# The last 64 channels of the second image moved behind its middle channels in a two-image convolution kernel

## The chip, the cores and the metric

The kernel runs on all 8 cores of one Trainium2 chip. Every core computes two images of its own, and the cores exchange nothing. The metric is the device time in microseconds of the slowest core.

On each core the engines work side by side: TensorE (PE) multiplies matrices, VectorE (DVE) and ScalarE (ACT) work element by element, GpSimd (POOL) does a few steps and issues some DMAs, and SyncE (SP) issues all loads and stores. Each engine works off its own list in order, and semaphores make it wait for others.

## The reference

`x` has 16 images of 256 channels and 128 x 128 pixels, in f32. Two layers follow each other, each of the form "group norm, then a function, then add to x":

```python
# layer 0
x = x + _L0_conv_ref(_gn(x), ...)   # 64 channels: Haar transform, 3x3 depthwise, inverse Haar;
                                    # the other 192 pass; then batch norm (constants) and silu
# layer 1
x = x + _L1_conv_ref(_gn(x), ...)   # W = softplus(P) * mask + eps * eye; einsum('oi,bihw->bohw', W, x)

def _gn(v, G=32, eps=1e-5):         # mean and variance of each group of 8 channels of one image
    m = jnp.mean(g, axis=(2, 3, 4), keepdims=True)
    s = jnp.var(g, axis=(2, 3, 4), keepdims=True)
    return ((g - m) / jnp.sqrt(s + eps)).reshape(v.shape)
```

So each image needs the statistics of x per channel group before any silu, and the statistics of the result of layer 0 per channel group before the 256 x 256 product. Each of the two is a point at which all pixels of a group must have been seen.

## The kernel before, in words

The 256 channels of an image are cut into three parts: A (the first 64, which are convolved), D (the last 64) and C (the 128 in the middle). A and D have 64 channels, so two halves of the image lie on the 128 lanes; they have 8 chunks of 512 KB each, and C has 16. A chunk lives in one slot of the on-chip memory.

For image 0 the steps are: load, statistics (`stats`, on DVE from `bn`, with one small matmul that sums over lanes), the factors from them (`scales`), `silu` on ACT, the sum x + silu (`add` on DVE, or `copy`, a DMA issued by POOL that adds while it writes), the squares of the sum (`square`, on ACT or DVE), then the second statistics (`stats2_ad` for A and D together, `stats2_c` for C, each with a small matmul), the matrix with the norm folded in (`weights_ad`, `weights_c`, on DVE), the sums for the bias (`bias_sums`), and 32 outputs. Output `e` of image `n` is one 128 x 1024 tile in PSUM: `product_t` adds A and D (8 records of 64 rows in the trace for image 0), `product_c` adds C (4 records of 128 rows). Where both stand together the order table says `result`. `empty` moves the tile from PSUM to a stage buffer (on ACT or DVE), `store` writes it to memory. There are three PSUM tiles and three stage buffers, so output e needs `empty` of e - 3, and that `empty` needs the `store` of an earlier output to have landed.

Image 1 does the same, beside the products of image 0. Its data comes into slots that become free: 8 chunks of A and 2 more have slots of their own (`SPARE`), 3 more take the room of the Haar transform when the convolutions are over (`conv_done`), and the last 19 chunks (the list `LATE`) take the slots that image 0's products have read. A `load` of `LATE` waits on SP for `mm_done`, the count of finished outputs, in steps of four: three chunks wait for 4, then four each for 8, 12, 16 and 20. For image 1 each product is made of three (L555 to L567): ACT rounds a pair of chunks (`high`), DVE takes the rest (`low`), and PE multiplies the pieces, 12 records for a `product_t` and 6 for a `product_c`.

The order of the steps on each engine is written out by hand as a table (`ACT_ORDER`, `DVE_ORDER`, `PE_ORDER`, `POOL_ORDER`, `SP_ORDER`, L85 to L149). No scheduler changes it; an engine whose next step is not ready waits, and everything behind it on that engine waits too. Image 1's silus share three buffers in turn (`SILU_UNITS`): the fourth silu waits until the first one's sum is written, and, where DVE squares that sum, until the square is done too.

The lines that matter below: SP's `load` L449 to L457 and `store` L459 to L462; PE's small matmuls L518 (`stats`), L523 (`stats2_ad`), L528 (`stats2_c`), L534 (`bias_sums`), and the products L543 (`product_t`) and L551 (`product_c`); ACT's silu L678, square L702, `high` L723, `empty` L731; DVE's `bn` L865, `add` L984, `stats2` L1003 to L1014, `weights` L1034 to L1094, `empty` L1106; POOL's `copy` L781.

Of the kernel before, what the change touches and what calls it, by code (L numbers as in the profile page):

```python
# [20 lines left out]
P = 128  # L21
# [36 lines left out]
EARLY_D = HAAR_SLOT - SPARE - POS  # L58
AFTER_CONV = EARLY_D + SLOTS - HAAR_SLOT


def slot_tables():
# [5 lines left out]
    late = [(D, q) for q in reversed(range(AFTER_CONV, POS))] + [(C, k) for k in range(PLACES)]  # L68
    left = freed[MORE_STAGES:]
    d[1] = [SPARE + POS + q for q in range(AFTER_CONV)] + left[:POS - AFTER_CONV][::-1]  # L70
    c[1] = left[POS - AFTER_CONV:len(late)]
# [6 lines left out]
def steps(text):  # L78
# [9 lines left out]
    silu_c0 5 6, square_c0 0, silu_c0 2, square_c0 3, silu_c0 7, square_c0 1 5 2, empty0 0 1 2 3, silu_a1 0 1 2  # L88
    3, empty0 5, silu_a1 4 5, empty0 7 8, silu_d1 0 5, empty0 9, square_a1 5, silu_d1 7, empty0 10, silu_d1 6,
    square_a1 4, silu_d1 2, square_a1 3, silu_a1 6, silu_d1 1, empty0 12, square_d1 1, empty0 15, silu_d1 4,  # L90
    square_a1 0, square_d1 5, empty0 16, square_d1 0, empty0 17, square_d1 2, silu_d1 3, square_a1 2, silu_a1 7,
    empty0 19, square_a1 1, square_d1 7 3, square_a1 7, empty0 20, square_a1 6, empty0 21, square_d1 4, empty0
    22, silu_c1 0 9 1 5 8 7 4 2, square_c1 0 8, high1 0, silu_c1 13 14 6, square_c1 2, silu_c1 10, square_c1 5,
    silu_c1 12, square_c1 9, silu_c1 3, square_c1 7, high1 1, silu_c1 11, empty0 28, silu_c1 15, square_c1 12 10
    1 6, high1 2, empty0 30 31, high1 3, empty1 1, high1 4, empty1 2, high1 5 6, empty1 3, high1 7, empty1 4,
    high1 8, empty1 5, high1 9 10 11, empty1 7 8, high1 12 13, empty1 9 10, high1 14 15 16, empty1 13, high1 17,
    empty1 15, high1 18 19, empty1 16, high1 20 21 22 23, empty1 19 20, high1 24 25, empty1 22, high1 26 27,
    empty1 24, high1 28 29, empty1 25, high1 30, empty1 26, high1 31, empty1 28 29 30 31
# [3 lines left out]
    setup0 0, haar0 0, bn_a0 2, haar0 1 2, bn_a0 3, haar0 3, raw_weights0 0, bn_a0 0 6 1, haar0 4, bn_a0 7 5 4,  # L102
# [1117 lines left out]
```

## Time and profile before

| | |
|---|---|
| median of 3 runs | 343.47 us (343.09 to 344.0) |
| the profiled execution's own time | 344.45 us |
| its span, slowest core (core 3) | 342.6 us |
| spans of the eight cores | 333.8 to 342.6 us |
| PE busy | 301.4 us, 88% |
| DVE busy | 264.0 us, 77% |
| ACT busy | 227.5 us, 66% |

The span is the time from the first to the last instruction of the core; the 1.85 us between it and the execution's own time lie around it. Image 0's first complete products begin at 119.65 us. Image 0's products fill most of the next 124 us, image 1's most of the rest, and the last product ends at 338.34 us.

To read the profile: a busy share is an average over the whole span, so a stage is judged by the waits in it. In the timeline each row is a run of like instructions on one engine with its start, its length, the source line and the count; a number in square brackets is the time that the engine stood idle before it, and what ended that. The granted clock is the share of PE's full rate of 2.4 GHz.

### The profile page before, as it was taken

The page shows a single profiled execution, that of the slowest core. Times are in us where ns is not written, and L with a number is a line of the kernel's source. Part 1 is how long each engine was busy: PE and PEld are TensorE (multiplying, and loading weights), DVE is VectorE, ACT ScalarE, POOL GpSimd, SP SyncE. Part 2 cuts the span into 40 slices and gives each one's busy share as a digit, 9 for nine tenths or more (in the row PEclk, how much of TensorE's full clock was granted, in tenths as well). Part 3 has the DMA queues.
Part 4 walks back from the last instruction along what each step waited for, and adds up shares of the span by engine and source line. Part 5 has one row for each costly group of instructions (what it writes and reads, how often), then busy time and mean ns, then how long its engine had stood idle before and what let it go on. Part 6 is the DMA issues. An engine that isn't in the chain of part 4 may idle for free.

```text
span 342.6 us, 3618 instructions; the slowest of 8 cores (333.8 to 342.6 us)
## 1 busy us (share of the span) xinstructions
PE 301.4 (88%) x1180; PEld 159.9 (47%) x1180; DVE 264.0 (77%) x503; ACT 227.5 (66%) x300; POOL 38.9 (11%) x44
## 2 busy tenths in 40 slices
PE   0198989639799899799999979999699999999994
PEld 0043434214344444244444323434477787777773
DVE  5798999999988995987679879999744645574640
ACT  4007996967999039629949869999646673634643
POOL 1362002465310000000000000122000000000000
PEclk9999999969989999899999998999899999999998
DMA  7999999982886736668879782989533543535354
GB/s 188 308 335 331 354 310 329 339 257 53 168 168 122 234 135 147 283 176 317 289 277 350 224 331 90 235 248 211 199 123 127 232 194 141 227 126 235 152 228 184
DMA packets 21155, 76.90 MB, mean 224 GB/s; under 512 B 2320, under 2 KB 3344, under 8 KB 20496
## 3 DMA queue, kind: packets, MB, share of 16 engines
q1 hardware_dynamic: 19552, 68.28, 56.4%
q0 software_dynamic: 1584, 8.39, 12.4%
q8 instruction: 9, 0.15, 0.2%
q14 instruction: 10, 0.08, 0.1%
HBM read 34.58 MB, written 33.55 MB: 199 GB/s over the span
## 4 chain that ended last, share of the span: by engine, by line
PE 56%; DVE 20%; DMA 13%; issue 5%; ACT 2%; POOL 1%; SPq 1%; ACTq 0%; DVEq 0%; POOLq 0%
PE mm L551 23%; PE mm L543 22%; DVE bnst L865 7%; DMA xs_all<-in_x 5%; PE mm L512 5%; DMA xs_all<-silu 5%; PE bias_scratch L492 4%; DMA out_x<-stage 3%; DVE xs_all L984 2%; DVE small_values L817 2%; ACT silu L678 2%; DVE xs_all L938 1%; DVE silu L990 1%; SPq L457 1%; PE bias_scratch L534 1%
## 5 line engine op out<-in xcount | busy, mean ns | idle before, releaser
L865 DVE BATCH_NORM_STATS2 bnst<-xs_all 128x6 f32<-128x512 f32 x100 | 62.1, 682 | 7.6 <-DMA xs_all<-in_x 7.5
L512 PE MATMUL mm<-xs_all,lhs 128*128 128x512 f32 x96 | 48.3, 658 | 17.6 <-DVE xs_all L938 17.6
L543 PE MATMUL mm<-xs_all,lhs 64*128 64x512 f32 x256 | 60.4, 612 | 0.8 <-ACT stage L731 0.6
L1085 DVE TENSOR_TENSOR parts<-xs_all,parts 128x1024 fp32r<-128x1024 f32 x32 | 38.4, 1221 | 20.8 <-ACT parts L723 20.6
L731 ACT ACTIVATE stage<-mm,small_values 128x1024 f32<-128x1024 f32 x26 | 28.8, 1108 | 32.7 <-PE mm L551 24.5
L702 ACT ACTIVATE junk<-xs_all 128x1024 fp8e4<-128x1024 f32 (+1 forms) x37 | 49.1, 1326 | 1.9 <-DVE xs_all L984 0.7
L543 PE MATMUL mm<-parts 64*128 64x512 f32 x384 | 48.8, 405 | 0.2 <-ACT xs_all L731 0.2
L551 PE MATMUL mm<-parts 128*128 128x512 f32 x192 | 46.5, 396 | 0.0
L723 ACT ACTIVATE parts<-xs_all 128x1024 fp32r<-128x1024 f32 x32 | 32.8, 1052 | 20.3 <-PE mm L551 13.9
L543 PEld LDWEIGHTS mm<-parts 64*128 64x128 f32 x384 | 36.9, 190 | 11.3 <-issue 2.1
L543 PEld LDWEIGHTS mm<-xs_all,lhs 64*128 64x128 f32 x256 | 24.0, 192 | 35.4 <-issue 33.0
L551 PEld LDWEIGHTS mm<-parts 128*128 128x128 f32 x192 | 35.3, 188 | 10.3 <-issue 2.5
L512 PEld LDWEIGHTS mm<-xs_all,lhs 128*128 128x128 f32 x96 | 19.7, 211 | 41.9 <-issue 41.9
L551 PE MATMUL mm<-xs_all,lhs 128*128 128x512 f32 x80 | 36.8, 610 | 2.1 <-DVE stage L1106 2.1
L1106 DVE TENSOR_SCALAR stage<-mm,small_values 128x1024 f32<-128x1024 f32 x18 | 23.1, 1283 | 18.4 <-PE mm L543 8.8
L678 ACT ACTIVATE silu<-xs_all,small_values 128x1024 f32<-128x1024 f32 (+1 forms) x26 | 33.7, 1296 | 3.5 <-DVE small_values L920 1.1
L731 ACT ACTIVATE xs_all<-mm,small_values 128x1024 f32<-128x1024 f32 x16 | 17.7, 1109 | 21.3 <-PE mm L551 13.7
L984 DVE TENSOR_TENSOR xs_all<-xs_all,silu 128x1024 f32<-128x1024 f32 (+1 forms) x19 | 24.0, 1277 | 3.7 <-ACT silu L678 3.7
L551 PEld LDWEIGHTS mm<-xs_all,lhs 128*128 128x128 f32 x80 | 14.6, 190 | 21.7 <-issue 18.8
L551 PE MATMUL mm<-last_c,lhs 128*128 128x512 f32 x48 | 24.4, 644 | 0.0
L512 PE MATMUL mm<-xs_all,u 128*128 128x512 f32 x48 | 21.9, 592 | 0.0
L694 ACT ACTIVATE junk<-xs_all 128x1024 fp8e4<-128x1024 f32 x8 | 8.4, 1056 | 19.9 <-DMA xs_all<-in_x 19.4
(129 smaller groups left out, 296.8 us busy)
## 6 DMA issues: line engine op xcount, KB each, us to landing
xs_all<-in_x SPq DMA_DIRECT2D x58, 512.0 KB, 13.0
out_x<-stage SPq DMA_DIRECT2D x44, 512.0 KB, 3.1
out_x<-xs_all SPq DMA_DIRECT2D x20, 512.0 KB, 2.8
last_c<-in_x SPq DMA_DIRECT2D x6, 512.0 KB, 19.5
xs_all<-stage POOLq DMA_DIRECT2D x3, 1024.0 KB, 7.0
xs_all<-silu POOLq DMA_DIRECT2D x6, 512.0 KB, 5.2
xs_all<-silu POOLq DMA_DIRECT2D x1, 1024.0 KB, 7.0
last_c<-silu POOLq DMA_DIRECT2D x1, 1024.0 KB, 7.0
```

The costliest lines, as they stand in the source:

```text
L492: last = pe.matmul(sums_bank(part), grp_half, chunk_of(part, 0, q)[:, h * HALF:(h + 1) * HALF], start=(of[0][2], 0) == (q, h), stop=(of[-1 ...
L512: last = pe.matmul(conv_bank(pb), tap_matrix(tap), cpad[:, pb * BROWS + dy:pb * BROWS + dy + BROWS, dx:dx + QW], start=tap == 0, stop=tap ...
L543: last = pe.matmul(buffer[:, a * HALF:(a + 1) * HALF], lhs_of[lanes, 1 + i, m * P:(m + 1) * P], chunk[lanes, :], start=first and i == 0, s ...
L551: last = pe.matmul(buffer[:, a * HALF:(a + 1) * HALF], lhs_of[:, 0, m * P:(m + 1) * P], chunk, start=first, stop=last_of_unit)
L678: act.activation(silu_unit(name, n, q), tile_of(part, n, q), ACT.Silu, scale=pas_s[:, n, part:part + 1], bias=pas_b[:, n, part:part + 1], ...
L702: act.activation(junk[:, 0:GRAIN[n] * CHUNK], x1, ACT.Square, saturate=False, accum_out=squares[:, n, column:column + 1]).then_inc(squared ...
L723: act.activation(in_two(high_tile(j)), halves(LAST, j)[0], ACT.Identity).then_inc(high_ready, 1)
L731: act.activation(stage_buffer(at), mm[at % RING][:, :], ACT.Identity, bias=bias[:, n, e % 2:e % 2 + 1]).then_inc(emptied_act, 1)
L865: last = dve.bn_stats(bnst[:, row + h, :], chunk_of(part, n, q)[:, h * HALF:(h + 1) * HALF])
L984: dve.tensor_tensor(x1, x1, silu_unit(name, n, k), ALU.add).then_inc(added_dve, 1)
L1085: dve.tensor_tensor(in_two(low_tile(j)), halves(LAST, j)[0], in_two(high_tile(j)), ALU.subtract) \
L1106: dve.tensor_scalar(stage_buffer(at), mm[at % RING][:, :], bias[:, n, e % 2:e % 2 + 1], None, ALU.add) \
```

## The change

Image 1's parts are loaded in another order. Before, D took the slots that are free first and C the late ones; now C is loaded in A's wake and D comes last. The 19 late chunks are now C 5 to 15 and then D in the order of `LATE_D`, behind the same gates (three chunks behind 4 outputs, four behind each of 8, 12, 16 and 20). The tables of all engines are written anew from the first product on; ahead of it `haar1 3` and `add_a0 3` trade places on DVE, two of image 1's `bn_a` trade places, and the loads of D that stood there are loads of C.

With that come smaller edits. The semaphore that told PE of both matrices is split in two, so that C's can come first. `bn_d` of image 1 has a buffer of its own, in the unused half of a scratch tile of ACT, and waits once for image 0's squares. `weights_c` of image 1 waits for image 0's bias sums, as `weights_ad` did. POOL's copies of image 1 are 8 (C 2, 8, 7, D 0, 3, 2, 4, 1) where they were 6 (C 7, 2, 6, 12, 3, 11). DVE squares 5 tiles of image 1 where it squared 7, and ACT the rest. The setup of DVE is split into two steps that still follow each other, and a step `warm` is written that no table calls.

```diff
-EARLY_D = HAAR_SLOT - SPARE - POS
-AFTER_CONV = EARLY_D + SLOTS - HAAR_SLOT
+EARLY_C = HAAR_SLOT - SPARE - POS
+AFTER_CONV = EARLY_C + SLOTS - HAAR_SLOT
+LATE_D = (0, 4, 5, 6, 1, 7, 2, 3)
...
-    late = [(D, q) for q in reversed(range(AFTER_CONV, POS))] + [(C, k) for k in range(PLACES)]
+    late = [(C, q) for q in range(AFTER_CONV, PLACES)] + [(D, q) for q in LATE_D]
     left = freed[MORE_STAGES:]
-    d[1] = [SPARE + POS + q for q in range(AFTER_CONV)] + left[:POS - AFTER_CONV][::-1]
-    c[1] = left[POS - AFTER_CONV:len(late)]
+    left[:2] = left[1::-1]
+    c[1] = [SPARE + POS + q for q in range(AFTER_CONV)] + left[:PLACES - AFTER_CONV]
+    d[1] = [left[late.index((D, q))] for q in range(POS)]
...
 POOL_ORDER = steps("""
     vertical0 0 2 4 5 6 7, vertical1 0, copy_d0 3, vertical1 1 2 3 4 5, copy_c0 3 4, vertical1 6, copy_c0 5 2,
-    copy_c1 7 2 6 12 3 11
+    copy_c1 2 8 7, copy_d1 0 3 2 4 1
 """)
...
+            bnst_d = after_pairs.enter_context(nc.sbuf_tensor("bnst_d", [P, 2 * POS, 6], F32))
...
-                if n and part == D and EARLY_D <= q < AFTER_CONV:
+                if n and part == C and EARLY_C <= q < AFTER_CONV:
...
-                if e == 0:
-                    pe.wait_ge(lhs_ready, 2 * n + 1)
+                if ("ad", n) not in weights_seen:
+                    pe.wait_ge(lhs_ad_ready, n + 1)
+                    weights_seen.add(("ad", n))
...
+                if n and part == D and row == 0:
+
+                    dve.wait_ge(squared_act, max(through(SQUARES_ACT, *t) for t in SQUARES_ACT if t[1] == 0))
...
             def weights_c(n):
                 wait_statistics("weights_c", n, 0)
                 less = roots(n, 4, C, 1)
+                if n:
+
+                    dve.wait_ge(bias_mm, n)
```

PE, before, in image 0's last ten outputs and the start of image 1's. `scratch` is where the small matmuls of the statistics write (L518 is `stats` of C here, L523 `stats2_ad`, L528 `stats2_c`), `parts` are image 1's pieces, and one matmul of image 0 here is two records in the trace.

```order
L551 MATMUL mm<-last_c,lhs 128x512 x2
L518 MATMUL scratch<-small_values,cn 128x2
L551 MATMUL mm<-last_c,lhs 128x512 x2
L543 MATMUL mm<-xs_all,lhs 128x512 x4
L523 MATMUL scratch<-small_values,cn 128x4
...
L543 MATMUL mm<-parts 128x512 x12
L551 MATMUL mm<-last_c,lhs 128x512 x2
L528 MATMUL scratch<-small_values,cn 128x2
L543 MATMUL mm<-parts 128x512 x24
L534 MATMUL bias_scratch<-small_values,wt 128x1 x6
L551 MATMUL mm<-parts 128x512 x24
```

PE, now, at the same place: the same matmuls are L527 (`stats`, of D here), L537 (`stats2_c`), L532 (`stats2_ad`), L543 (`bias_sums`), L552 (`product_t`) and L560 (`product_c`).

```order
L527 MATMUL scratch<-small_values,cn 128x2
L560 MATMUL mm<-last_c,lhs 128x512 x4
L552 MATMUL mm<-xs_all,lhs 128x512 x4
...
L537 MATMUL scratch<-small_values,cn 128x2
L560 MATMUL mm<-last_c,lhs 128x512 x2
L552 MATMUL mm<-xs_all,lhs 128x512 x8
L560 MATMUL mm<-last_c,lhs 128x512 x4
L560 MATMUL mm<-parts 128x512 x6
L532 MATMUL scratch<-small_values,cn 128x4
L560 MATMUL mm<-parts 128x512 x6
L552 MATMUL mm<-xs_all,lhs 128x512 x4
L543 MATMUL bias_scratch<-small_values,wt 128x1 x6
L552 MATMUL mm<-parts 128x512 x48
```

The statistics of C, which stood nine outputs ahead of image 0's end, are now that of D; C's moved to the middle of image 0 (behind 15 `product_t`), `stats2_c` comes three outputs ahead of the end and `stats2_ad` last, with two `product_c` of image 1 around it, which need C's matrix alone.

SP, before, from the first stores of image 0 on:

```order
L462 DMA out_x<-stage 128x1024 [waits emptied_act] x2
L457 DMA xs_all<-in_x 128x1024 [waits mm_done] x3
L462 DMA out_x<-stage 128x1024 [waits emptied_act] x2
L462 DMA out_x<-stage 128x1024 [waits emptied_dve]
L462 DMA out_x<-stage 128x1024 [waits emptied_act]
L457 DMA xs_all<-in_x 128x1024 [waits mm_done]
```

SP, now, from the same stores on:

```order
L465 DMA out_x<-stage 128x1024 [waits emptied_act] x2
L460 DMA xs_all<-in_x 128x1024 [waits mm_done]
L465 DMA out_x<-stage 128x1024 [waits emptied_act]
L460 DMA xs_all<-in_x 128x1024 [waits mm_done]
L465 DMA out_x<-stage 128x1024 [waits emptied_dve]
L460 DMA xs_all<-in_x 128x1024 [waits mm_done]
L465 DMA out_x<-stage 128x1024 [waits emptied_dve]
```

The third store stands behind one load of the first gate where it stood behind three, and the fourth behind two.

## Rows read from the trace of the kernel before

**Rows 1.** The page, parts 1 and 2: engines' busy time, and PE's granted clock by slices.

```profile
PE 301.4 (88%) x1180; PEld 159.9 (47%) x1180; DVE 264.0 (77%) x503; ACT 227.5 (66%) x300; POOL 38.9 (11%) x44
PEclk9999999969989999899999998999899999999998
```

**Rows 2.** Timeline, PE: start, length, line, operation, count, idle before and its end.

```profile
119.65 7.11 PE L551 MATMUL mm<-xs_all,lhs 128*128 128x512 f32 x16
126.81 7.14 PE L543 MATMUL mm<-xs_all,lhs 64*128 64x512 f32 x32
...
141.36 2.64 PE L551 MATMUL mm<-xs_all,lhs 128*128 128x512 f32 x4 [2.07 <-DVE stage L1106]
143.93 8.13 PE L543 MATMUL mm<-xs_all,lhs 64*128 64x512 f32 x32
...
203.39 0.38 PE L518 MATMUL scratch<-small_values,cn 128*128 128x2 f32 x2 [2.17 <-DVE small_values L878]
...
244.00 0.38 PE L528 MATMUL scratch<-small_values,cn 128*128 128x2 f32 x2 [3.01 <-DVE small_values L1014]
244.55 4.61 PE L543 MATMUL mm<-parts 64*128 64x512 f32 x24 [0.17 <-ACT xs_all L731]
249.09 1.50 PE L534 MATMUL bias_scratch<-small_values,wt 128*128 128x1 f32 x12
...
333.94 4.40 PE L551 MATMUL mm<-parts 128*128 128x512 f32 x18
```

**Rows 3.** Stretches: busy times, granted clock (third from the right), DMA share, GB/s.

```profile
140.00:150.00 10.00, 8.64 (x28) 3.51 (x30) 9.95 (x15) 6.20 (x10) 0.00 (x0) 0.83 0.44 127
```

**Rows 4.** Timeline, SP: loads behind the gates of 4 and of 12 outputs.

```profile
128.83 1.29 SPq L457 DMA_DIRECT2D xs_all<-in_x  x3
...
161.49 3.09 SPq L457 DMA_DIRECT2D xs_all<-in_x  x4
```

**Rows 5.** The chain that ended last: start, length, what (DMA from issue to landing).

```profile
130.16 9.76 DMA out_x<-stage
...
189.75 0.34 SPq L457
...
190.61 8.87 DMA xs_all<-in_x
199.50 2.54 DVE bnst L865 x4
```

**Rows 6.** Timeline, DVE: first and last of image 1's `stats2_ad`, then of `weights_ad`.

```profile
206.19 0.16 DVE L1003 TENSOR_REDUCE small_values<-x_sums 128x1 f32<-128x8 f32 x1
...
207.16 0.15 DVE L1014 TENSOR_SCALAR small_values<-small_values 128x1 f32<-128x1 f32 x1
...
229.89 0.15 DVE L1034 TENSOR_SCALAR small_values<-scratch 128x2 f32<-128x2 f32 x1
...
234.34 0.69 DVE L1094 TENSOR_TENSOR parts<-lhs,parts 128x512 fp32r<-128x512 f32 x1
```

**Rows 7.** Timeline, ACT: image 1's first silu of C, squares, an `empty`.

```profile
206.31 1.24 ACT L678 ACTIVATE silu<-xs_all,small_values 128x1024 f32<-128x1024 f32 x1 [1.09 <-DVE small_values L920]
...
224.08 1.04 ACT L702 ACTIVATE junk<-xs_all 128x1024 fp8e4<-128x1024 f32 x1
...
240.45 1.06 ACT L702 ACTIVATE junk<-xs_all 128x1024 fp8e4<-128x1024 f32 x1
...
244.40 1.11 ACT L731 ACTIVATE stage<-mm,small_values 128x1024 f32<-128x1024 f32 x1
```

**Rows 8.** Timelines of POOL and ACT: a copy's issue, and the silu that waited for it.

```profile
216.80 0.86 POOL L781 DMA_DIRECT2D xs_all<-silu  x1 [1.82 <-ACT silu L678]
222.84 1.24 ACT L678 ACTIVATE silu<-xs_all,small_values 128x1024 f32<-128x1024 f32 x1 [0.72 <-DMA xs_all<-silu]
```

**Rows 9.** Timeline, PE of core 4, the shortest core: the first gate, and after `stats2_c`.

```profile
131.44 7.28 PE L551 MATMUL mm<-xs_all,lhs 128*128 128x512 f32 x16
...
237.24 3.02 PE L543 MATMUL mm<-parts 64*128 64x512 f32 x24 [0.17 <-ACT xs_all L731]
```

More of the change, by code:

```diff
@@ L485, in _, with warm @@
             pe.wait_ge(params_in, 16)
+            def warm(k):
+                if k == 0:
+                    pe.wait_ge(haar_done, 1)
+                pe.matmul(scratch[:, P:HALF], eye, cn[:, 0:HALF - P], start=True, stop=True)
             def sums(part, q):
@@ L567, in split_products @@
                 return last
+            weights_seen = set()
             def wait_bank(n, e):
@@ L593, in product_c @@
                     wait_bank(n, e)
-                if e == 0:
-                    pe.wait_ge(lhs_ready, 2 * n + 2)
+                if ("c", n) not in weights_seen:
+                    pe.wait_ge(lhs_c_ready, n + 1)
+                    weights_seen.add(("c", n))
                 if n == LAST:
@@ L604, in _ @@
                     conv(n, k)
+                elif step == "warm":
+                    warm(k)
                 elif step.startswith("sums"):
@@ L857, in made_weights, with bn_rows @@
                 last.then_inc(weights_made, 1)
-            bn_at = (0, 2 * POS, 0)
+            def bn_rows(part, n):
+                if n and part == D:
+                    return bnst_d
+                return bnst[:, 2 * POS:, :] if part == D else bnst
             def bn(part, n, q):
-                row = bn_at[part] + 2 * BNS["adc"[part], n].index(("bn_" + "adc"[part], n, q))
+                row = 2 * BNS["adc"[part], n].index(("bn_" + "adc"[part], n, q))
+                to = bn_rows(part, n)
+                if n and part == D and row == 0:
+                    dve.wait_ge(squared_act, max(through(SQUARES_ACT, *t) for t in SQUARES_ACT if t[1] == 0))
                 dve.wait_ge(x_in[n][part][q], 16)
                 for h in range(2):
-                    last = dve.bn_stats(bnst[:, row + h, :], chunk_of(part, n, q)[:, h * HALF:(h + 1) * HALF])
+                    last = dve.bn_stats(to[:, row + h, :], chunk_of(part, n, q)[:, h * HALF:(h + 1) * HALF])
                 last.then_inc(dve_step, 1)
@@ L1062, in weights_ad @@
                     last = split_weights(slice(1, 3))
-                last.then_inc(lhs_ready, 1)
+                last.then_inc(lhs_ad_ready, 1)
             def weights_c(n):
@@ L1076, in weights_c @@
                     last = split_weights(slice(0, 1))
-                last.then_inc(lhs_ready, 1)
+                last.then_inc(lhs_c_ready, 1)
             def low_part(j):
@@ L1132, in _ @@
                 elif step == "setup":
-                    setup()
+                    (folded_taps if k else folded_norm)()
                 elif step == "raw_weights":
```

97 lines of the change are left out of this document (49 added, 48 removed).

## The prediction

> **What bounds the kernel now.** I read the page first: PE is busy 88% of the span, DVE 77%, ACT 66%, and PE's granted clock dips in a few slices [rows 1]. PE is the bound as a mean, so what can be won is what PE loses between its products. For that I read PE's timeline from the first complete products at 119.65 us on [rows 2]. There 16 records (four `product_c`) take 7.11 us and 32 records (four `product_t`) 7.14 us, so either product costs 1.78 us. From 119.65 to `stats2_c` of image 1 at 244.00 PE does 29 `product_t` and 32 `product_c` of image 0 and one `product_t` of image 1 (half of 3.02 us [rows 9]): 61 x 1.78 + 1.5 = 110.1 us of work in 124.4 us. So 14 us are lost, and three waits name 7.25 us of it: 2.07 (an `empty` on DVE), 2.17 (the statistics of C) and 3.01 (`stats2_c`) [rows 2]. Part of the rest is clock. After the first wait the products take 2.64 and 8.13 us where 1.78 and 7.14 are usual, 1.9 us more, and the stretch around it was granted 0.83, so part of it ran at the lower level of 1.2 GHz [rows 2, 3]. From 244.55 on PE hardly waits.
>
> What ends the waits comes next. The first goes back to the third store, which landed 9.76 us after its issue with three loads ahead of it [rows 4, 5]. The second is the last four loads of C: their gate of 20 outputs opens at 189.75, the last `bn` begins at 199.50, and PE gets the statistics at 203.39, 13.6 us after the gate [rows 2, 5]. The third is what C's statistics release: 16 silus, their sums and squares, nearly all of ACT's time from 206.31 to 241.5 [rows 7]. C, the larger part, comes last, and its work stands between the last load and image 1's second matrix.
>
> **The change, part by part.** What stands ahead of the first product is the same work: two swaps on DVE, one setup cut in two halves that follow each other, loads of C in the places of loads of D. I cost it at nothing and keep 119.65. The split semaphore, the wait of `bn_d` for image 0's squares (all ahead of ACT's first `empty` in its order) and that of `weights_c` for image 0's bias sums are met long before; nothing queues behind them. `warm` is never called.
>
> *The gates.* C now waits for 4, 8 and 12 outputs, D for 16 and 20. The 12th output now comes after 12 `product_c` and 9 `product_t`: 119.65 + 21 x 1.78 = 157.0, with the small matmul 157.3; it was 161.49 [rows 4], the first wait included.
>
> *The first wait.* The gate of 4 now opens 1.7 us later (two `product_t` are drawn ahead of the fourth `product_c`), but the third store has one load ahead, not three. If it landed after 9.76 us again, at about 141.0, `empty` (1.2) would end at 142.2, and PE, which wants the tile at 119.65 + 11 x 1.78 = 139.3 or a little later, would lose 2.7, with the clock's 1.9 some 4.6. If half the queue meant half the time, it would lose nothing. Core 4 loses nothing here even in the old order [rows 9]. I take 1.5. Gate of 12: 158.8.
>
> *The statistics of C.* Four loads behind a gate, `bn`, aggregate: 13.6 us as before, so 172.4. PE stands at that matmul at 119.65 + 28 x 1.78 + 1.5 = 171.0 and waits 1.4. If DVE comes late with the ten `bn` in a row that stand here, this grows one for one; two of them took 2.54 us [rows 5]. ACT's first silu follows 2.9 us later (203.39 to 206.31), at 175.3.
>
> *ACT's queue.* From there to the last square that `stats2_ad` needs ACT has 24 silus, 19 squares, 4 `empty` and 2 `high`: 24 x 1.24 + 19 x 1.04 + 6 x 1.11 = 56.2 us [rows 7]. Before, the queue of the same kind was 16, 10, 1 and 2, 33.6 us by the same rows, and took 35.2, a factor of 1.048 for waits. So 58.9 us, to 234.2. PE's own waits don't lengthen it unless an `empty` in it is late.
>
> *Where D goes.* Its last four loads wait for the 20th output, at 119.65 + 38 x 1.78 = 187.3, with 2.9 us of waits 190.2. With 13.6 and 2.9 more D's silus could begin at 206.7. ACT's queue reaches the first at 175.3 + 1.048 x (16 x 1.24 + 9 x 1.04 + 3 x 1.11) = 209.4. So D's loads are covered by C's silus, with 2.7 us to spare; past that every microsecond counts in full.
>
> *Copies and squares.* Two more copies (POOL 0.86 us each, on an idle engine), two fewer squares on DVE and two more on ACT, which are in the sum. A copy holds its silu buffer some 6 us (issue 216.80, the silu that waited for it 222.84 [rows 8]).
>
> *A rule of the Trainium skill on that.* The row has 6.0 us for 512 KB. DMA: Bandwidth & Descriptors, section "Anatomy of one DMA — SWDGE (gpsimd) path", puts such a DMA at about 2 us plus its bytes by 436 GB/s, an estimate of 3.2 us; the trace doesn't agree. With it the buffers would come free earlier, and the sum would be that of the third rival.
>
> *The second matrix.* `stats2_c` falls 11.7 us ahead of the queue's end, at about 223, while PE could be there at 220.5: a wait of 2 to 3 us, but three outputs of image 0 and one `product_c` of image 1 (11 us with the clock's loss) then fill PE until `stats2_ad`. That one comes 1.1 us after the last square (first to last step at 206.19 and 207.16 [rows 6]), takes 0.4 on PE, and `weights_ad` takes 5.1 (229.89 to 235.03 [rows 6]): 240.8. Beside these lie one `product_c` of image 1, the last `product_t` of image 0 and the bias sums, 1.5 + 1.8 + 1.5 = 4.8 us, if the clock is full. At half rate they would overrun by 2 us at most. Core 3 lost 1.6 us after its wait of 3.01 (4.61 for 24 records, where core 4 took 3.02 [rows 2, 9]). I take 1.0. Image 1's first `product_t` begins at 241.8.
>
> *A second rule.* TensorE: Matmul & The Clock Gate in the Trainium skill, "Part 1: The HAM clock gate", says that an idle array is dropped to half rate until it has been busy again. Core 3's rows agree, core 4's at the same wait don't. By the rule alone the overrun would be the full 2.0, and the sum 1.0 higher.
>
> *The rest.* From 244.55 to the last product's end at 338.34 are 93.8 us [rows 2]. Of it go the bias sums (1.5), the clock's loss (1.6) and two `product_c` (4.40 for three, so 2.9), now done; one `product_t` (1.5) comes back: 89.3 us. PE did not wait there, and I cost the new order in it at nothing; its cover is three PSUM tiles. 241.8 + 89.3 = 331.1. Behind it the last `empty` and stores keep 342.6 - 338.34 = 4.3: span 335.4. With 1.85 around it 337.2, against the execution's own 344.45: 7.2 us less. That execution lay 1.0 above the median; on the median 343.47 it is **336.3**.
>
> **The rivals.** *1. Slower: the copies set the end.* D's silus share three buffers. On one of them C 7's copy must land before D 7, D 2's before D 1, and D 1's before the last square: three copies in a row. I took 6.0 us each, within the factor. At the 9.76 that a DMA behind others took here [rows 5] each would cost 3.8 more, 11.3 in all; about 1 of it lies beside queued work. That is +10: 346.5. It decides from 8.7 us a copy on. Against it: all loads are over by then, so only stores compete.
>
> *2. No change.* The same mechanism at 8 to 8.7 us, or D's loads 10 us late: within 1 us of 343.5.
>
> *3. The copies are quick and the queue has no waits:* 58.9 becomes 56.2: 333.6.
>
> *4. The early wait stays in full,* 4.6 for 1.5: 339.4, and up to 342 if the queue's factor doubles too.
>
> *5. The change does more than that:* PE alone bounds. Without waits PE reaches image 1's first `product_t` at 119.65 + 61 x 1.78 + 2.9 + 1.5 = 232.6, which gives 327. ACT's sum of 56 us speaks against it.
>
> **How the numbers follow.** Forecast 0.59, rival 1 0.09, rival 2 0.08, rival 3 0.07, rival 4 0.14, rival 5 0.03. A measurement can tell 0.3%, 1.0 us, from no change, so below 342.4 is faster: 0.59 + 0.07 + 0.14 + 0.03 = 0.83; the same 0.08; slower 0.09. Bounds: no early loss (-1.5), no waits in the queue (-2.7), no clock loss (-1.0) give 331.1; the early loss in full (+3.1), twice the waits (+2.7) and the clock's 2.0 (+1.0) give 343.1, so I take 331 to 342.5.
>
> **What would show it.** Right: the statistics of C on PE near 172 us, ACT almost without gaps from 175 to 234, `stats2_ad` the last statistics and near 235, image 1's first `product_t` near 242, and PE full from there. Wrong: the third store landing as late as before; DVE still in `bn` after the last load of C; ACT waiting for DMAs in D's silus; or PE waiting for an `empty` in image 1.

## The result and the profile after

The changed kernel takes **337.69 us** (median, 337.42 to 338.24), beside 343.61 us for the kernel before on the same chip (343.09 to 344.0): a ratio of 0.985, 95% interval 0.9818 to 0.9883. The forecast was 336.3 us, range 331.0 to 342.5. The profiled execution took 338.24 us with a span of 336.4 on core 4; the eight spans run from 329.7 to 336.4 us. Four of the runs on record, of before and of two experiments, lie in a slower state (346 to 374 us), and the medians and ratios below leave them out.

The page of the kernel after, parts 1 and 2, which answers to [rows 1]:

```profile
PE 297.8 (89%) x1180; PEld 157.9 (47%) x1180; DVE 268.5 (80%) x506; ACT 221.5 (66%) x295; POOL 38.8 (12%) x46
PEclk9999999958999999999999999999899999999999
```

PE does the same 1180 matmuls in 3.6 us less busy time, and the row of the clock has fewer dips: part of the gain is clock that is no longer lost behind waits. The timeline of PE on core 4, the slowest (start, length, line, operation, count, and in brackets the idle time before and what ended it), answers to [rows 2]:

```profile
117.03 5.40 PE L560 MATMUL mm<-xs_all,lhs 128*128 128x512 f32 x12
...
135.49 3.70 PE L560 MATMUL mm<-xs_all,lhs 128*128 128x512 f32 x8
139.12 5.42 PE L552 MATMUL mm<-xs_all,lhs 64*128 64x512 f32 x24
144.47 7.13 PE L560 MATMUL mm<-xs_all,lhs 128*128 128x512 f32 x16
151.53 5.42 PE L552 MATMUL mm<-xs_all,lhs 64*128 64x512 f32 x24
...
169.70 0.38 PE L527 MATMUL scratch<-small_values,cn 128*128 128x2 f32 x2 [1.65 <-DVE small_values L903]
...
204.83 0.38 PE L527 MATMUL scratch<-small_values,cn 128*128 128x2 f32 x2 [0.99 <-DVE small_values L903]
...
210.60 1.98 PE L560 MATMUL mm<-last_c,lhs 128*128 128x512 f32 x4
212.52 3.70 PE L552 MATMUL mm<-xs_all,lhs 64*128 64x512 f32 x16
...
221.87 0.38 PE L537 MATMUL scratch<-small_values,cn 128*128 128x2 f32 x2
...
230.47 1.98 PE L560 MATMUL mm<-last_c,lhs 128*128 128x512 f32 x4 [0.85 <-ACT stage L746]
...
235.21 0.38 PE L532 MATMUL scratch<-small_values,cn 128*128 128x4 f32 x2 [1.36 <-DVE small_values L1039]
...
240.83 7.35 PE L552 MATMUL mm<-parts 64*128 64x512 f32 x48 [0.39 <-DVE parts L1122]
...
329.12 3.04 PE L560 MATMUL mm<-parts 128*128 128x512 f32 x12
```

Between 118 and 168 us PE shows no wait; the first wait of before, 2.07 us and the slow products behind it, is gone. The other waits stand in new places, and none is as long as the three of before: 1.65 for C's statistics, 0.99 for D's, 0.85 for an `empty`, 1.36 for `stats2_ad`, 0.39 for the weights, and three of 0.67, 0.26 and 0.49 that are not shown. The statistics L537 (`stats2_c`), which cost 3.01 before, cost nothing. But the sum behind 160 us, 6.7 us, is not smaller than that of core 3 before, 5.9: between the two slowest cores the waits fall by the first one alone, and the means below show more.

Of the other engines on core 4, DVE's `empty` of output 4, and SP's loads behind 12 and 20 outputs, answering to [rows 4, 5]:

```profile
135.52 1.28 DVE L1134 TENSOR_SCALAR stage<-mm,small_values 128x1024 f32<-128x1024 f32 x1 [0.87 <-DMA out_x<-stage]
```

```profile
155.28 2.12 SPq L460 DMA_DIRECT2D xs_all<-in_x  x4
...
189.06 4.68 SPq L460 DMA_DIRECT2D xs_all<-in_x  x4
```

And ACT's timeline, answering to [rows 7, 8]: the first silu of C, two later ones that waited for a sum on DVE, the first of D, the last of D, and the last square.

```profile
172.62 1.24 ACT L693 ACTIVATE silu<-xs_all,small_values 128x1024 f32<-128x1024 f32 x1 [1.98 <-DVE small_values L945]
...
181.64 1.24 ACT L693 ACTIVATE silu<-xs_all,small_values 128x1024 f32<-128x1024 f32 x1 [0.57 <-DVE xs_all L1009]
...
185.10 1.24 ACT L693 ACTIVATE silu<-xs_all,small_values 128x1024 f32<-128x1024 f32 x1 [0.91 <-DVE xs_all L1009]
...
208.38 1.24 ACT L693 ACTIVATE silu<-xs_all,small_values 128x1024 f32<-128x1024 f32 x1 [0.71 <-DVE small_values L945]
...
226.10 1.24 ACT L693 ACTIVATE silu<-xs_all,small_values 128x1024 f32<-128x1024 f32 x1 [1.45 <-DMA xs_all<-silu]
...
232.79 1.06 ACT L717 ACTIVATE junk<-xs_all 128x1024 fp8e4<-128x1024 f32 x1
```

`empty` 4 still waits for its store, but it is done at 136.8, ahead of the product that wants the tile: that is the `product_c` of output 7, the second four of the eight records from 135.49 on, which begins at 137.3 by an estimate from half of their 3.70 us. So the first wait is gone with half a microsecond to spare. ACT is nearly full from 172.62 on. Its waits are 0.57, 0.91 and 0.39 us (1.87 in all) for sums on DVE that hold a silu buffer, 0.71 for D's factors and 1.45 for the landing of a copy.

One core of each trace is a thin base, since the cores of one kernel differ by 3 to 9 us in their spans. As means over the eight cores, from PE's timelines: PE's waits between 118 and 160 us fall from 1.08 to 0.00 us and those after 160 from 6.20 to 4.43, and the end of the last product comes at 328.75 instead of 334.32. From image 0's bias sums to that end, the stretch that the change rewrites, it is 212.98 instead of 217.54 us, 4.6 less. Of these 2.9 are waits; most of the other 1.7 is clock, to judge by the median of the granted clock over the cores, 0.982 after 0.972.

### The profile page after: what moved, and what is told of

Its sections match the earlier page's. It is cut to its first block, busy times and chain, and to the rows that moved or that the text cites. A ratio compares the mean times of both kernels' runs of the same rounds, so it can differ in the third digit from the quotient of the medians.

```text
span 336.4 us, 3622 instructions; the slowest of 8 cores (329.7 to 336.4 us)
## 1 busy us (share of the span) xinstructions
PE 297.8 (89%) x1180; PEld 157.9 (47%) x1180; DVE 268.5 (80%) x506; ACT 221.5 (66%) x295; POOL 38.8 (12%) x46
## 4 chain that ended last, share of the span: by engine, by line
PE 46%; DVE 25%; DMA 13%; ACT 6%; issue 5%; POOL 2%; SPq 1%; ACTq 0%; DVEq 0%; POOLq 0%
PE mm L552 18%; PE mm L560 18%; DMA xs_all<-in_x 10%; DVE bnst L890 7%; PE mm L521 5%; PE bias_scratch L501 4%; DVE xs_all L1009 3%; ACT junk L717 2%; DVE small_values L832 2%; ACT silu L693 2%; DMA xs_all<-silu 2%; DMA out_x<-stage 2%; DVE bnst_d L890 1%; DVE xs_all L963 1%; SPq L460 1%
## 5 line engine op out<-in xcount | busy, mean ns | idle before, releaser
L521 PE MATMUL mm<-xs_all,lhs 128*128 128x512 f32 x96 | 47.0, 642 | 16.8 <-DVE xs_all L963 16.8
L552 PE MATMUL mm<-xs_all,lhs 64*128 64x512 f32 x256 | 60.1, 604 | 1.1 <-ACT xs_all L746 0.7
L890 DVE BATCH_NORM_STATS2 bnst<-xs_all 128x6 f32<-128x512 f32 x84 | 51.8, 678 | 6.5 <-DMA xs_all<-in_x 6.5
L738 ACT ACTIVATE parts<-xs_all 128x1024 fp32r<-128x1024 f32 x32 | 32.5, 1052 | 31.2 <-PE mm L560 20.4
L717 ACT ACTIVATE junk<-xs_all 128x1024 fp8e4<-128x1024 f32 (+1 forms) x39 | 51.2, 1312 | 2.1 <-DVE xs_all L1009 0.4
L552 PE MATMUL mm<-parts 64*128 64x512 f32 x384 | 48.4, 404 | 0.9 <-DVE parts L1113 0.5
L746 ACT ACTIVATE stage<-mm,small_values 128x1024 f32<-128x1024 f32 x24 | 26.6, 1107 | 32.4 <-PE mm L560 13.1
L560 PE MATMUL mm<-parts 128*128 128x512 f32 x192 | 47.2, 399 | 0.0
L552 PEld LDWEIGHTS mm<-parts 64*128 64x128 f32 x384 | 36.8, 190 | 11.6 <-issue 2.7
L560 PEld LDWEIGHTS mm<-parts 128*128 128x128 f32 x192 | 35.3, 188 | 10.8 <-issue 2.3
L552 PEld LDWEIGHTS mm<-xs_all,lhs 64*128 64x128 f32 x256 | 23.1, 186 | 34.4 <-issue 29.4
L560 PE MATMUL mm<-xs_all,lhs 128*128 128x512 f32 x80 | 36.3, 601 | 0.0
L1134 DVE TENSOR_SCALAR stage<-mm,small_values 128x1024 f32<-128x1024 f32 x20 | 25.5, 1278 | 4.9 <-DMA out_x<-stage 3.2
L560 PEld LDWEIGHTS mm<-xs_all,lhs 128*128 128x128 f32 x80 | 14.6, 190 | 20.3 <-issue 19.6
L560 PE MATMUL mm<-last_c,lhs 128*128 128x512 f32 x48 | 23.2, 613 | 0.8 <-ACT stage L746 0.8
L796 POOL DMA_DIRECT2D xs_all<-silu x9 | 7.8, 868 | 119.9 <-ACT silu L693 119.6
L1009 DVE TENSOR_TENSOR xs_all<-xs_all,silu 128x1024 f32<-128x1024 f32 (+1 forms) x17 | 21.4, 1278 | 0.2 <-ACT silu L693 0.2
```

What stands on the lines that cost most here:

```text
L521: last = pe.matmul(conv_bank(pb), tap_matrix(tap), cpad[:, pb * BROWS + dy:pb * BROWS + dy + BROWS, dx:dx + QW], start=tap == 0, stop=tap ...
L552: last = pe.matmul(buffer[:, a * HALF:(a + 1) * HALF], lhs_of[lanes, 1 + i, m * P:(m + 1) * P], chunk[lanes, :], start=first and i == 0, s ...
L560: last = pe.matmul(buffer[:, a * HALF:(a + 1) * HALF], lhs_of[:, 0, m * P:(m + 1) * P], chunk, start=first, stop=last_of_unit)
L717: act.activation(junk[:, 0:GRAIN[n] * CHUNK], x1, ACT.Square, saturate=False, accum_out=squares[:, n, column:column + 1]).then_inc(squared ...
L738: act.activation(in_two(high_tile(j)), halves(LAST, j)[0], ACT.Identity).then_inc(high_ready, 1)
L746: act.activation(stage_buffer(at), mm[at % RING][:, :], ACT.Identity, bias=bias[:, n, e % 2:e % 2 + 1]).then_inc(emptied_act, 1)
```

## The experiments

Two theories stood at the start: that of the prediction (the late order gives most of the gain, through ACT's queue; the first wait is a smaller term), and that small moves at the start give it. Times are medians; ratios are to the kernel before, measured beside each on the same chip (342.7 to 343.1 us). A difference from after is one of medians unless it is said to be one of ratios, and carries the differences between chips: before's own median was 343.61 beside after.

### The start: the swap on DVE

The trace of after starts its first complete products earlier (117.03 against 119.65). Of the small edits ahead of them the swap on DVE was tried. First it was undone in the kernel after, then made in the kernel before:

```diff
-haar1 2, scales0 2, add_a0 3, haar1 3 4,
+haar1 2, scales0 2, haar1 3, add_a0 3, haar1 4,
```

> The changed kernel with one small move ahead of the first product undone (DVE's haar1 3 again ahead of add_a0 3). Theory: the swap was no matter of nothing. In the changed profile all cores start the first complete products within 115.3 to 116.6 us (bias sums of image 0), before it was 115.9 to 118.3, and the three late cores of before were those where PE stood idle for 1.9 to 2.1 us ahead of image 1's second convolution pair and lost 1.7 us of clock behind it. Undone, two or three cores should show that again and the time should be 338.2 to 339.7. Rival: the late cores were chance, and all of the gain is the order of C and D: 337.3 to 338.1.

```diff
-haar1 2, scales0 2, haar1 3, add_a0 3,
-haar1 4, add_a0 2,
+haar1 2, scales0 2, add_a0 3,
+haar1 3 4, add_a0 2,
```

> The kernel before with the swap on DVE alone (add_a0 3 ahead of haar1 3). Theory: the cores that start late (117.4 to 118.3 us) start by 116.6, PE's idle time ahead of the convolutions stays under 1.3 us and costs no clock, and the slowest core gains 0.5 to 2 us: 341.6 to 343.1. Rival (chance): 343.2 to 344.0.

Undone: 337.86 us, 0.9873 (0.9853 to 0.9894), and image 0's bias sums start at 115.3 to 116.7 us on the cores, as in after (115.3 to 116.6). Made in before: 341.74, 0.9976 (0.9958 to 0.9995), bias sums at 114.9 to 117.3, where the one trace of before has 115.8 to 118.3. So the swap is worth nothing in the one kernel and about 0.8 us (0.2 to 1.4 by the interval) in the other. As means over the cores the bias sums start at 116.1 to 116.8 us in the three traces that have all of the old start (before and two kernels below), and at 115.6 to 116.3 in the nine that have all of the new one. So of the 2.6 us by which core 4 starts earlier than core 3 did about half a microsecond may be the change, by the swap or by the other small edits there, which were not tried; the rest is a difference between cores and executions.

### The first wait: stores between loads

SP's new order puts stores between the three loads of the first gate. Undone in after:

```diff
-load_c1 6, store0 2, load_c1 5, store0 3, load_c1 7, store0 4 5,
+load_c1 6 5 7, store0 2 3 4 5,
```

> The changed kernel with the three loads of the first gate (C 6, 5, 7) again ahead of the third store. Theory: the first wait comes back: the third store lands about 3 us later on the slow cores, PE waits 1 to 2.7 us for the empty of output 4 and loses up to 1.9 us of clock, and the gate of 12 outputs and with it all of the later chain moves by as much: 339 to 341. Rival: C's loads land earlier for it, which gives back what the store loses, or the later queue absorbs it: 337.3 to 338.1.

340.86 us, 0.9959 (0.9935 to 0.9983): **3.2 us slower than after**, 3.7 by the ratios. PE and then DVE, timelines of this kernel on core 6, its slowest:

```profile
140.78 3.17 PE L560 MATMUL mm<-xs_all,lhs 128*128 128x512 f32 x4 [2.85 <-DVE stage L1134]
```

```profile
139.45 1.28 DVE L1134 TENSOR_SCALAR stage<-mm,small_values 128x1024 f32<-128x1024 f32 x1 [4.34 <-DMA out_x<-stage]
```

The store behind three loads holds `empty` 4 for 4.34 us, PE waits 2.85 (1.4 to 3.1 on the cores), and its next four records take 3.17 where 1.98 is usual: wait and clock together, as in [rows 2]. In the new kernel this one line of SP's table is worth over half as much as the whole change. What is left without it, 1.4 us by the ratio and 2.0 by the medians, is what C first and D last, with all that goes with them, bring under the old order of the stores.

The same in the kernel before:

```diff
-load_d1 7 5 6, store0 2 3 4 5, load_c1 0,
+load_d1 7, store0 2, load_d1 5, store0 3, load_d1 6, store0 4 5, load_c1 0,
```

> The kernel before with the third and fourth store placed between the three loads of the first gate, as the changed kernel has it. Theory: the wait for the empty of output 4 (2.07 us on core 3, with 1.9 of clock behind it) goes on most cores and the later gates move with it: 340.6 to 342.2. Rival: D's loads land later instead, the bn of D 5 waits on DVE ahead of the same empty, and nothing is won: 343.2 to 344.4.

342.71 us, 1.0015 (0.9993 to 1.0036): no gain, against the theory; the median lies between its range and the rival's, and DVE's rows show the rival's mechanism. DVE of this kernel on core 4, its slowest:

```profile
135.85 1.29 DVE L865 BATCH_NORM_STATS2 bnst<-xs_all 128x6 f32<-128x512 f32 x2 [3.68 <-DMA xs_all<-in_x]
...
138.18 1.28 DVE L1106 TENSOR_SCALAR stage<-mm,small_values 128x1024 f32<-128x1024 f32 x1
```

`empty` 4 (the second row) does not wait for its store any more, but `bn_d1 5` stands ahead of it on DVE and waits 3.68 us for its load. Two causes held the same `empty`, and one was taken away. So the next kernel takes both: the interleaved stores, and

```diff
-add_a1 0, edges1 3, bn_d1 5, add_a1 1, empty0 4, bn_d1 7,
+add_a1 0, edges1 3, add_a1 1, empty0 4, bn_d1 5 7,
```

> The kernel before, with the stores of outputs 2 to 5 put between the loads of D7, D5, D6 on SP, and VectorE's bn_stats of D5 moved behind empty 4. Theory (the first wait of image 0's products, 1.9 to 4.6 us by core, is for output 4's staging buffer, which comes free with an early store, and in the run with the interleave alone it was VectorE's wait for D5's load that held empty 4 back): empty 4 by 135.5 us instead of 137.5 to 139, PE's first wait under 1 us, the time 340.3 to 341.7. Rival (another engine's order, above all the copies or the gate of the late loads, takes the gain back): PE's first wait goes but the time stays at 342.3 to 343.5.

341.31 us, 0.9964 (0.9939 to 0.9988). The theory holds. DVE's `empty` 4 on core 4 of this kernel, which now waits for PE itself:

```profile
133.94 1.28 DVE L1106 TENSOR_SCALAR stage<-mm,small_values 128x1024 f32<-128x1024 f32 x1 [0.31 <-PE mm L551]
```

PE's waits before 160 us are 0.04 as a mean. Two lines of the old tables give 1.2 us by the ratio and 1.8 by the medians, without C and D changing places.

So the parts of the change don't simply add up. From this kernel to after, with the first wait gone in both, the rest of the change brings 3.6 us by the medians and 3.9 by the ratios; with the old order of the stores it brought 1.4 to 2.0. The means over the cores, of one trace each, point to why. The first wait is 2.3 us in the new kernel with its loads first, but 1.1 in before, so there is less to win there. And where it is taken out of the old order, PE's wait for C's statistics grows from 2.1 to 2.9 us: most of what was won is lost again at the next wait, which is 0.9 us in after.

### The last stage: ACT's queue or the copies

In the sum, ACT's queue of 58.9 us set `stats2_ad`, and the copies were hidden in its factor. One kernel shortens ACT's queue: four squares of C read 8 values per lane only. Their sums of squares leave the rest of these tiles out.

```diff
-act.activation(junk[:, 0:GRAIN[n] * CHUNK], x1, ACT.Square, saturate=False,
+words = 8 if (part, n, q) in ((C, 1, 9), (C, 1, 14), (C, 1, 3), (C, 1, 8)) else GRAIN[n] * CHUNK
+act.activation(junk[:, 0:words], x1[:, 0:words], ACT.Square, saturate=False,
```

> The changed kernel, with four of ACT's squares of image 1 (C 9, 14, 3, 8, all behind D's first silu) over 8 pixels of each lane in place of 1024, so the sum of squares leaves out the rest: about 0.85 us each, 3.4 us out of ACT's queue ahead of the last statistics. Theory (ACT's queue sets stats2_ad on the slowest core): PE's waits of 0.85 for an empty of ACT and of 1.36 for stats2_ad go, 1.5 to 2.5 us in all, and then PE's own products bound: 335.2 to 336.3. Rival (PE or DVE sets the end, ACT only looks full): 337.2 to 338.2.

The next does the same four squares twice, so ACT's queue is longer:

```diff
+if (part, n, q) in ((C, 1, 9), (C, 1, 14), (C, 1, 3), (C, 1, 8)):
+    act.activation(junk[:, 0:CHUNK], x1, ACT.Square, saturate=False,
+                   accum_out=squares[:, n, column:column + 1]).then_inc(squared_twice, 1)
...
 act.activation(junk[:, 0:GRAIN[n] * CHUNK], x1, ACT.Square, saturate=False,
```

> The changed kernel with the same four squares of ACT done twice, 1.24 us each, 5 us more in ACT's queue. Theory: nearly all of it shows, 4 to 5.5 us with some clock lost in the longer wait: 341.7 to 343.4. Rival (3 us or more of slack in ACT's queue): under 340.

The third halves the copies of D; half of x + silu of these five tiles is left out.

```diff
-pool.dma_start(tile_of(part, n, q), silu_unit("silu_" + "adc"[part], n, q), accum_op=ALU.add) \
+words = HALF if n and part == D else GRAIN[n] * CHUNK
+pool.dma_start(tile_of(part, n, q)[:, 0:words], silu_unit("silu_" + "adc"[part], n, q)[:, 0:words],
```

> The changed kernel with POOL's five copies of D adding only half of each tile (512 of 1024 words per lane), so they land earlier. Theory: in the changed profile ACT waits 1.1 to 2.4 us per core for one copy (D 2's, ahead of silu D 1), so 0.3 to 1.3 us are to be won: 336.4 to 337.5. Rival (the prediction's first: three copies in a row set the end): 3 us or more, under 335.

| | us | ratio to before | against after |
|---|---|---|---|
| ACT lighter by four squares | 337.05 | 0.9825 (0.9801 to 0.9848) | -0.6 |
| ACT heavier by four squares | 341.44 | 0.9948 (0.9925 to 0.9972) | +3.75 |
| copies of half the length | 335.62 | 0.9793 (0.9764 to 0.9822) | -2.1 |

Four squares of 1.04 us taken from ACT bring 0.6 us, where the theory had 1.5 to 2.5, and the interval overlaps that of after (0.9818 to 0.9883); four added cost 3.75, a little under the theory's 4 to 5.5. Copies of half the length land in 3.7 us where whole ones take 5.1 (medians of five), ACT's rows show no wait for them, and 2.1 us are won, more than the theory's 0.3 to 1.3 and less than the rival's 3. ACT's rows in the lighter kernel, core 7, its slowest, show where the rest of the four squares' time went:

```profile
214.38 1.25 ACT L693 ACTIVATE silu<-xs_all,small_values 128x1024 f32<-128x1024 f32 x1 [1.15 <-DVE silu L1016]
217.83 1.24 ACT L693 ACTIVATE silu<-xs_all,small_values 128x1024 f32<-128x1024 f32 x1 [0.88 <-DMA xs_all<-silu]
...
223.68 1.25 ACT L693 ACTIVATE silu<-xs_all,small_values 128x1024 f32<-128x1024 f32 x1 [1.11 <-DMA xs_all<-silu]
...
228.47 1.24 ACT L693 ACTIVATE silu<-xs_all,small_values 128x1024 f32<-128x1024 f32 x1 [1.18 <-DMA xs_all<-silu]
```

These are 4.3 us in four waits for silu buffers, three of them held by copies: ACT catches up with the copies and waits. PE in the heavier kernel (core 3), and in the one with half copies (core 3), at the same statistics:

```profile
225.33 0.59 PE L538 MATMUL scratch<-small_values,cn 128*128 128x2 f32 x2 [4.35 <-DVE small_values L1045]
```

```profile
235.79 0.39 PE L532 MATMUL scratch<-small_values,cn 128*128 128x4 f32 x2 [0.74 <-DVE small_values L1041]
```

The heavier queue puts the wait at `stats2_c`, where the prediction had looked for 2 to 3 us; the shorter copies halve the one at `stats2_ad`. So queue and copies end together: most of what ACT is relieved of comes back as waits for copies, and the copies are not hidden but cost up to 2 us.

### Looking for a better version

Two orders were moved: an `empty` ahead of the last silu on ACT, which waits there anyway, and an `add` ahead of the late `bn` on DVE.

```diff
-square_d1 7, silu_d1 1, square_d1 2, high1 1, empty0 28, square_d1 3
+square_d1 7, empty0 28, silu_d1 1, square_d1 2, high1 1, square_d1 3
...
-bn_d1 1 2 3 7, add_c1 9, stats1 1,
+bn_d1 1, add_c1 9, bn_d1 2 3 7, stats1 1,
```

> The changed kernel with two moves. ACT's empty of output 28 goes ahead of silu D 1, into the time in which ACT waits for a copy; DVE's add of C 9 goes ahead of the last three bn of D, into the time in which DVE waits for their loads. Theory: D's statistics come 1.1 us earlier, ACT's last square about 1 us earlier, PE's wait of 0.85 for the empty goes: 336.3 to 337.2. Rival: the copies then hold ACT for as much longer: 337.4 to 338.0.

338.97 us, 0.9893 (0.986 to 0.9927): 1.3 above after, with intervals that overlap (its six runs lie at 338.0 three times and at 339.9 to 341.3 three times), so no gain, and a loss is likely but not shown. ACT's last square and PE's wait at `stats2_ad`, core 5, the slowest:

```profile
233.50 1.06 ACT L717 ACTIVATE junk<-xs_all 128x1024 fp8e4<-128x1024 f32 x1 [1.96 <-DMA xs_all<-silu]
```

```profile
235.92 0.59 PE L532 MATMUL scratch<-small_values,cn 128*128 128x4 f32 x2 [2.51 <-DVE small_values L1039]
```

The silu that starts the last copy stands behind the `empty` now, so the copy landed later, and the last square waited 1.96 for it: the wait moved to a place with no work behind it, and PE's wait at `stats2_ad` grew from 1.36 to 2.51. That is the rival's mechanism, at a time above its range.

Next, POOL adds D's five tiles itself instead of copying them:

```diff
-copy_c1 2 8 7, copy_d1 0 3 2 4 1
+copy_c1 2 8 7, add_d1 0 3 2 4 1
```

> The kernel after, with image 1's five accumulating copies of D (512 KB each, 5.1 us from issue to landing) made additions on POOL, 128x1024 each: an estimate of 2.5 us, from 1.27 us for POOL's 128x512 addition. Theory (the chain copy D2, silu D1, copy D1, last square is as late as ScalarE's queue): ScalarE's waits of 1.4 us for a copy's landing go, the last stage ends as it did with copies of half the length, 335.2 to 336.4 us. Rival (ScalarE's queue alone sets the end, copies are hidden): 337.2 to 338.2. Second rival (POOL's additions hold up VectorE's, which then take longer than the 1.22 us per 128x1024 of now): 338.5 or more, with VectorE's mean above 1.3 us between 210 and 232 us.

346.42 us, 1.0104 (1.0077 to 1.0131), **8.7 slower than after**: the second rival. POOL and DVE of this kernel, core 3:

```profile
208.43 3.09 POOL L791 TENSOR_TENSOR xs_all<-xs_all,silu 128x1024 f32<-128x1024 f32 x1 [4.80 <-ACT silu L693]
215.34 2.36 POOL L791 TENSOR_TENSOR xs_all<-xs_all,silu 128x1024 f32<-128x1024 f32 x1 [3.82 <-ACT silu L693]
```

```profile
209.22 3.38 DVE L1015 SCALAR_TENSOR_TENSOR silu<-xs_all 128x1024 f32<-128x1024 f32 x1
...
213.67 1.27 DVE L1134 TENSOR_SCALAR xs_all<-mm,small_values 128x1024 f32<-128x1024 f32 x1
214.87 1.27 DVE L1134 TENSOR_SCALAR stage<-mm,small_values 128x1024 f32<-128x1024 f32 x1
216.06 2.72 DVE L1009 TENSOR_TENSOR xs_all<-xs_all,silu 128x1024 f32<-128x1024 f32 x1
```

DVE's square takes 3.38 us where 1.22 is usual and its `add` 2.72, both while POOL adds; the `empty` that reads PSUM keeps its 1.27. 3.38 is nearly the rest of POOL's addition (208.43 + 3.09 - 209.22 = 2.30) and the square's own 1.22. The Trainium skill, SBUF — State Buffer, section "🔬 SBUF: two separate sides", says that a DVE operation with two inputs in SBUF and a GpSimd operation that reads SBUF lock each other out for whole instructions; the trace agrees.

Then the copy for which silu D1 waits became an `add` on DVE:

```diff
-stats2_c1 0, low1 0, add_d1 5,
+stats2_c1 0, add_d1 2, low1 0, add_d1 5,
...
-copy_c1 2 8 7, copy_d1 0 3 2 4 1
+copy_c1 2 8 7, copy_d1 0 3 4 1
```

> The kernel after, with the copy of tile 2 of image 1's D (for whose landing ScalarE's last silu, D1, waits 1.3 to 2.4 us) made an addition on VectorE behind stats2_c; squares stay where they are. VectorE gets 1.2 us more between 222 and 234 us, where it has waits of 1.0 and 0.3 to 1.4 us. Theory (the copies are as late as ScalarE's queue): the wait ahead of silu D1 goes, VectorE's own queue is then the next bound, stats2_ad comes 0.3 us (core 4) to 1.2 us (core 2) earlier: 336.3 to 337.4 us. Rival (VectorE's queue is as late as the other two, and what is given to it comes back in full): 337.5 to 338.7.

337.51 us, 0.9853 (0.9829 to 0.9877): the same as after, at the edge of the rival's range. PE's last two waits ahead of the second matrix, core 5:

```profile
234.04 1.66 PE L560 MATMUL mm<-parts 128*128 128x512 f32 x6 [1.16 <-DVE stage L1134]
236.44 0.39 PE L532 MATMUL scratch<-small_values,cn 128*128 128x4 f32 x2 [0.74 <-DVE small_values L1039]
```

The wait ahead of silu D1 is gone and that at `stats2_ad` halves (1.36 to 0.74), but DVE has the 1.2 us instead, and PE waits 1.16 for its `empty`. Three resources, ACT, DVE and the copies, end within a microsecond or two of each other; work passed between them gained nothing measurable. No version tried that computes everything is measurably faster than after.

### D's loads

The prediction gave D's last loads 2.7 us to spare. One store was put ahead of them:

```diff
-load_d1 1 2 3 7, store0 19 20
+store0 19, load_d1 1 2 3 7, store0 20
```

> The kernel after, with the store of output 19 put ahead of the last four loads of image 1's D on SP, so that these start later, by an estimate 3 to 4.5 us (output 19 is emptied by VectorE at about 192 us, the loads are issued from 186 to 189). Theory (D's loads have no cover left: in the kernel after D's scales already hold ScalarE for 0.4 to 0.7 us): nearly the whole delay shows in ScalarE's first silu of D, the time is 340.0 to 342.5. Rival (the 2.7 us to spare that the prediction gave D's loads are there): the time is 337.6 to 339.2.

338.21 us, 0.9879 (0.985 to 0.9908), by its time the rival's. But the delay was smaller than estimated: from C's statistics to the start of these loads the traces have 20.4 us for 18.6, as means over the cores, so 1.8 us in place of 3 to 4.5. In the same means the time on PE from C's statistics to D's grew by 1.6 us (33.6 to 35.2), and from C's statistics to image 1's bias sums by 1.8 (67.7 to 69.5). In the trace the delay thus shows in full, as the theory has it; the slowest cores span 336.4 us in both kernels, and the median rose by 0.5, by the ratios 1.0, with intervals that overlap. Whether the missing microsecond is a difference between executions was not settled.

## Why the prediction came out as it did

The direction and the range held, and the mechanism is there: C's statistics on PE at 169.7, `stats2_ad` last and at 235.2, PE full from image 1's first `product_t` on but for one wait of 0.49. Several sizes were off, and that the time came so near is in part luck. Counted from the first complete products to the end of the span, the sum was 3.6 us short (215.8 for 219.4): 2.3 in ACT's queue and 2.0 behind image 1's first `product_t`, less 0.6 between the two. A start taken 2.6 us too late hid most of it. The steps, with the forecast for core 3 and what core 4 shows:

| step | forecast | measured |
|---|---|---|
| first complete products start | 119.65 | 117.03 |
| first wait, with the clock behind it | 1.5 | 0 |
| C's statistics, after the gate of 12 | 13.6, at 172.4 | 14.4, at 169.7 |
| first silu of C to the end of the last square | 58.9 | 61.2 |
| D's loads, to spare | 2.7 | -0.7 |
| wait at `stats2_c` | 2 to 3 | 0 |
| image 1's first `product_t` | 241.8 | 240.83 |
| from there to the last product's end | 89.3 | 91.3 |
| span; execution | 335.4; 337.2 | 336.4; 338.24 |

- **The start, "costed at nothing"**: as an effect of the change about right, since the swap is worth nothing in after and about 0.8 us in before, and the mean starts differ by about half a microsecond. What missed is that 119.65 was the number of one late core. The table's 2.6 us must not be read as gain.
- **The first wait**: the term was mis-sized, 1.5 for 0. Its full price was bounded well: 4.6 by the rows, and the run without the interleaved stores gave 3.2 back. The forecast saw that the third store had fewer loads ahead, but priced that in the middle of two bounds. The store landed 6.6 us after its issue (128.91 to 135.5), where it took 9.76 before, just soon enough. The forecast had not seen that `bn` of a late tile held the same `empty` in the old order.
- **PE's own products, "either product costs 1.78 us"**: mis-sized. That is the price in runs of four: 7.06 us from 144.47 to 151.53. One `product_c` between two `product_t` takes 1.92 (210.60 to 212.52), at a granted clock of 1.00 too. From the first complete products to `stats2_c` core 4's 55 products take 101.3 us without the waits, with three small matmuls among them, where the forecast had 97.9. The kernel before alternates in places as well (1.91 us from 195.40 to 197.31 on core 3), so part of the 14 us that the prediction found lost there was never to be won.
- **ACT's queue**: 56.2 us of work took 61.2, a factor of 1.09 for 1.048, so this term was 2.3 us too small. ACT's rows have 4.0 us of the 5.0 as waits: 1.87 for sums on DVE, 1.45 for a copy and 0.71 for D's factors; most of the rest lies between squares that follow each other, which start 1.24 us apart (210.84 to 212.08) where the sum had 1.04. The sum left all this to its factor, or took it as covered.
- **D's cover, "2.7 us to spare"**: this step failed. The loads started 1.1 earlier than forecast (189.06), but D's statistics took 15.8 us from there, not 13.6: DVE has other work between the tiles, and waits 1.2 us for the loads. ACT was there at 207.67, also earlier than forecast, and waited 0.71. Four of the eight cores show this wait at 0.7 us, one at 0.4, three show none. Delaying the loads by 1.8 us moved image 1's bias sums by 1.8, so as a mean there was no cover left.
- **The copies, "within the factor"**: not quite. ACT waiting for DMAs in D's silus was one of the prediction's own signs of being wrong, and it showed: 1.45 us here, 0.7 to 2.4 at the longest on the eight cores. The copies cost up to 2 us (the run with half copies), by rival 1's mechanism at a fraction of its price: a copy took 5.1 us here (median of five), far from the 8.7 at which that rival decides. With the 1 us that rival 1 sets aside its two bounds should read 8.4 and 9.1, which changes nothing here.
- **The wait at `stats2_c`**: it did not come; PE was 1.4 us later than forecast there, by its dearer products, and the statistics about 1.2 earlier. PE waits at the `empty` (0.85) and at `stats2_ad` (1.36) instead.
- **The clock**: about the size forecast, elsewhere. The 1.0 us ahead of image 1's first `product_t` was not lost, but core 4's first 48 records took 7.35 us, 1.6 more than on core 2 (5.73), which shows in the rest. The bound of "2 us at most" for the overrun was not worked out from the rows: 4.8 us at half rate would be 9.6, beside the 5.1 of `weights_ad`.
- **What the gain is made of**: the forecast spread it over three waits. By the runs it depends on what is taken first: under the new order of the parts the interleaved stores are worth 3.2 to 3.7 us and the parts 1.4 to 2.0; under the old order the first wait is worth 1.2 to 1.8 and all else 3.6 to 3.9. The late order does what it says, but it replaces 6.2 us of waits behind 160 us (the mean over the cores) by 4.4 at new places: the work behind the last load is smaller, and three resources end together on it.

## What to carry to other kernels

Where a gain seems to come from a large reordering, undo its smallest line first, and make the same line in the old kernel too: here a store that waits behind three loads was worth 3.2 us in the new kernel and, with a second cause removed, 1.2 to 1.8 in the old one. A wait has as many causes as stand ahead of the waiting instruction on its engine, and removing one shows nothing while a second is as late. Before crediting a stage with cover, count what the preparing engine does between the last load and the release, not the load alone; and take a start or a cover from all cores, not from the slowest. A price read in a run of like steps does not hold where the steps alternate.

## What the hardware showed that was not expected

POOL's elementwise work is not free beside DVE's: 128x1024 additions on POOL of 2.4 to 3.1 us stretched DVE's operations with two inputs in SBUF from 1.22 to as much as 3.38 us, while its reads of PSUM kept 1.27. A copy by DMA, with 5.1 us twice as long, was the better choice by 8.7 us.

The granted clock is not fixed by the wait. Core 4 and core 2 of after came to image 1's first products behind the same two waits (1.36 and 0.39; 1.37 and 0.42 us); ahead of these core 4 had waited 0.85 us and core 2, which kept its clock, 1.80. Stretches of the two cores, the granted clock third from the right, first core 4, then core 2:

```profile
240.00:248.00 8.00, 7.61 (x52) 6.18 (x52) 4.46 (x7) 4.32 (x5) 0.00 (x0) 0.79 0.32 131
```

```profile
240.00:248.00 8.00, 7.58 (x62) 6.21 (x63) 5.99 (x10) 5.19 (x5) 0.00 (x0) 1.00 0.32 131
```

0.79 is the mean of a stretch that lay partly at 1.2 GHz, and it costs core 4 the 1.6 us. What decides it was not tried.
